# Attention steps in pairs over a ring of three score slots, in a transformer block on eight cores

## The edit

The ring has three slots of two banks (banks 0 to 5). The transposes of a block, and its projections (keys in one bank of the slot, values in the other), each take a turn in it. `claim` waits for whatever last used the slot. The loop goes by pairs of steps: two groups of scores, then the two products of the pair before. VectorE first copies the keys to `k_f` and the values to `V_op`, which frees the slot, and makes the three parts of the keys from the copy. `vT` has two buffers, `probs` has four, and `hid` shares the buffer of `gl`.

```diff
-SLOTS = 2
-PROBS = 3
+SLOTS = 3
+PROBS = 4
...
-TRANSPOSE_AT = {4: 1, 20: 2, 36: 3}
-PROJECT_AT = {5: 1, 22: 2, 38: 3}
+TRANSPOSE_AT = {2: 1, 10: 2, 18: 3}
+PROJECT_AT = {3: 1, 11: 2, 19: 3}
...
+def turns():
+    taken = []
+    for pair in range(STEPS // 2):
+        if pair in TRANSPOSE_AT:
+            taken.append((TRANSPOSES, TRANSPOSE_AT[pair]))
+        if pair in PROJECT_AT:
+            taken.append((PROJECTIONS, PROJECT_AT[pair]))
+        taken += [(SCORES, 2 * pair), (SCORES, 2 * pair + 1)]
+    return taken
+
+TURNS = (turns(), [(SCORES, j) for j in range(STEPS)])
...
+            def claim(p, turn):
+                if turn < SLOTS:
+                    return
+                what, i = TURNS[p][turn - SLOTS]
+                if what == SCORES:
+                    pe.wait_ge(S["exped"], STEPS * p + i + 1)
+                if what == TRANSPOSES:
+                    pe.wait_ge(S["vT_dve"], i + 1)
+                if what == PROJECTIONS:
+                    pe.wait_ge(S["k_kept"], i)
+                    pe.wait_ge(S["v_done"], i + 1)
...
-                if j >= SLOTS:
-                    pe.wait_ge(S["exped"], STEPS * p + j - SLOTS + 1)
+                claim(p, TURNS[p].index((SCORES, j)))
...
             def project(b):
+                claim(0, TURNS[0].index((PROJECTIONS, b)))
                 pe.wait_ge(S["vT_dve"], b + 1)
-                pe.wait_ge(S["k_left"], b)
-                pe.matmul(bank(K_BANK), wk_sb, vT[:, b, :], start=True, stop=True).then_inc(S["k_ps"], 1)
-                values(b, bank(T_BANK))
+                pe.matmul(keys_bank(b), wk_sb, vT[:, b % 2, :], start=True, stop=True).then_inc(S["k_ps"], 1)
+                values(b, values_bank(b))
...
-                for j in range(STEPS + 2):
-                    if p == 0 and j in TRANSPOSE_AT:
-                        transposes(TRANSPOSE_AT[j])
-                    if p == 0 and j in PROJECT_AT:
-                        project(PROJECT_AT[j])
-                    if j < STEPS:
-                        score(p, j)
-                    if j >= 2:
-                        product(p, j - 2)
+                for pair in range(STEPS // 2 + 1):
+                    if pair < STEPS // 2:
+                        if p == 0 and pair in TRANSPOSE_AT:
+                            transposes(TRANSPOSE_AT[pair])
+                        if p == 0 and pair in PROJECT_AT:
+                            project(PROJECT_AT[pair])
+                        score(p, 2 * pair)
+                        score(p, 2 * pair + 1)
+                    if pair:
+                        product(p, 2 * pair - 2)
+                        product(p, 2 * pair - 1)
...
-                dve.tensor_copy(vT[:, b, :], bank(T_BANK)).then_inc(S["vT_dve"], 1)
+                dve.tensor_copy(vT[:, b % 2, :], transposes_bank(b)).then_inc(S["vT_dve"], 1)
                 dve.wait_ge(S["k_ps"], b + 1)
-                dve.tensor_copy(k_parts[:, b, 0, :], bank(K_BANK)).then_inc(S["k_hi"], 1)
+                dve.tensor_copy(k_f[:, :], keys_bank(b)).then_inc(S["k_kept"], 1)
+                keep_values(b, values_bank(b))
+                dve.wait_ge(S["k_kept"], b)
+                dve.tensor_copy(k_parts[:, b, 0, :], k_f[:, :]).then_inc(S["k_hi"], 1)
                 dve.wait_ge(S["k_low"], b)
-                k_left(b, bank(K_BANK))
+                k_left(b, k_f[:, :])
                 dve.wait_ge(S["k_left"], b + 1)
                 dve.tensor_copy(k_parts[:, b, 1, :], rk[:, :]).then_inc(S["k_mid"], 1)
                 k_low(b)
-                keep_values(b, bank(T_BANK))
```

More of the change, by code:

```diff
@@ L51 @@
 ORDER = [(b, g, t) for b in range(NB) for g in range(NG) for t in range(TPB)]
-TRANSPOSE_AT = {4: 1, 20: 2, 36: 3}
-PROJECT_AT = {5: 1, 22: 2, 38: 3}
+TRANSPOSE_AT = {2: 1, 10: 2, 18: 3}
+PROJECT_AT = {3: 1, 11: 2, 19: 3}
 LOG_AT = {2: 1, 18: 2, 34: 3}
+SCORES, TRANSPOSES, PROJECTIONS = range(3)
+def turns():
[8 more added lines that the diff above has]
+TURNS = (turns(), [(SCORES, j) for j in range(STEPS)])
 RSTD, RSTD_1, RSTD_REST = 0, 3, 6
@@ L131, in build @@
         sp_tm = sb("sp_tm", [P, NT, D])
-        vT = sb("vT", [P, NB, BT])
+        vT = sb("vT", [P, 2, BT])
         hT = sb("hT", [P, QT])
@@ L138, in build @@
         sqq = sb("sqq", [P, QT], BF16)
-        rk = sb("rk", [P, BT])
+        rk, k_f = sb("rk", [P, BT]), sb("k_f", [P, BT])
         k_parts = sb("k_parts", [P, NB, PARTS, BT], BF16)
@@ L153, in build @@
         h2_T = sb("h2_T", [P, QT])
-        th, gl, hid = (sb(n, [P, NM, QT]) for n in ("th", "gl", "hid"))
+        th, gl = (sb(n, [P, NM, QT]) for n in ("th", "gl"))
         stat = sb("stat", [P, NT, 6])
@@ L171, in bank, with slot_of, score_slot, transposes_bank @@
             return ps[:, i, :]
-        def score_slot(j):
-            return ps[:, 2 * (j % SLOTS):2 * (j % SLOTS) + 2, :]
-        T_BANK, K_BANK = 4, 5
+        def slot_of(turn):
+            return 2 * (turn % SLOTS)
+        def score_slot(p, j):
+            i = slot_of(TURNS[p].index((SCORES, j)))
+            return ps[:, i:i + 2, :]
+        def transposes_bank(b):
+            return bank(slot_of(TURNS[0].index((TRANSPOSES, b))) if b else 4)
+        def keys_bank(b):
+            return bank(slot_of(TURNS[0].index((PROJECTIONS, b))))
+        def values_bank(b):
+            return bank(slot_of(TURNS[0].index((PROJECTIONS, b))) + 1)
         M_bank = bank(7)
@@ L187, in build @@
         q_hi q_left q_mid q_low qg_ready q_sq k_hi k_left k_mid k_low k_sq nk_ps kmax_ready nq_ps z_ready z_ln
-        bound shift_ready rest_ps gates_sb cb1_ready ffn_ready
+        bound shift_ready rest_ps gates_sb k_kept cb1_ready ffn_ready
         scores exped pv_done o_evac norm wo_ps h2_done h2T_ps h2T_done gate_ps up_ps gate_th
@@ L390, in _ @@
             act.wait_ge(S["rest_ps"], 1)
-            act.activation(mod[:, 2 * D:4 * D + 2], bank(T_BANK)[:, 0:2 * D + 2], ACT.Identity).then_inc(S["gates_sb"], 1)
+            act.activation(mod[:, 2 * D:4 * D + 2], bank(7)[:, 0:2 * D + 2], ACT.Identity).then_inc(S["gates_sb"], 1)
             def attend(p):
@@ L397, in attend @@
                     act.wait_ge(S["scores"], STEPS * p + j + 1)
-                    act.activation(probs[:, j % PROBS, :], score_slot(j), ACT.Exp).then_inc(S["exped"], 1)
+                    act.activation(probs[:, j % PROBS, :], score_slot(p, j), ACT.Exp).then_inc(S["exped"], 1)
                 act.preload_act_table_set("exp_and_others")
@@ L452, in _ @@
             pe.wait_ge(S["v_ready"], 1)
+            def claim(p, turn):
[9 more added lines that the diff above has]
+                    pe.wait_ge(S["v_done"], i + 1)
             def transposes(b):
                 if b:
+                    claim(0, TURNS[0].index((TRANSPOSES, b)))
                     pe.wait_ge(S["v_ready"], 2 * b + 1)
-                    pe.wait_ge(S["v_done"], b)
-                    if b == 1:
-                        pe.wait_ge(S["gates_sb"], 1)
                 else:
@@ L465, in transposes @@
                         pe.wait_ge(S["v_ready"], 2 * b + 2)
-                    to = bank(T_BANK)[:, P * t:P * (t + 1)] if b or t < 2 else bank(6)[:, P * (t - 2):P * (t - 1)]
+                    to = transposes_bank(b)[:, P * t:P * (t + 1)] if b or t < 2 else bank(6)[:, P * (t - 2):P * (t - 1)]
                     ins = pe.transpose(to, sp_tm[:, TPB * b + t, :], ident_sb)
@@ L473, in values @@
                 for t in range(TPB):
-                    ins = pe.matmul(to[:, P * t:P * (t + 1)], vT[:, b, P * t:P * (t + 1)], wv_sb, start=True, stop=True)
+                    ins = pe.matmul(to[:, P * t:P * (t + 1)], vT[:, b % 2, P * t:P * (t + 1)], wv_sb, start=True, stop=True)
                 ins.then_inc(S["v_ps"], 1)
@@ L492, in _ @@
             for i in range(2):
-                pe.matmul(bank(T_BANK)[:, 2 * D + i:2 * D + i + 1], wmod_sb[:, D * (4 + i):D * (5 + i)], silu_b[:, 0:1],
+                pe.matmul(bank(7)[:, 2 * D + i:2 * D + i + 1], wmod_sb[:, D * (4 + i):D * (5 + i)], silu_b[:, 0:1],
                           start=True, stop=True)
-            pe.matmul(bank(T_BANK)[:, 0:2 * D], silu_b[:, :], wmod_sb[:, 2 * D:4 * D], start=True, stop=True)\
+            pe.matmul(bank(7)[:, 0:2 * D], silu_b[:, :], wmod_sb[:, 2 * D:4 * D], start=True, stop=True)\
                 .then_inc(S["rest_ps"], 1)
-            keep_warm(6, bank(7))
+            keep_warm(6, bank(4))
             pe.wait_ge(S["k_low"], 1)
-            keep_warm(8, bank(7))
+            keep_warm(8, bank(4))
             pe.wait_ge(k_st[0], 16 * PARTS)
-            keep_warm(6, bank(7))
+            keep_warm(6, bank(4))
             def score(p, j):
@@ L518, in score @@
                     pe.wait_ge(K_loaded[b][g], 16)
-                if j >= SLOTS:
-                    pe.wait_ge(S["exped"], STEPS * p + j - SLOTS + 1)
+                claim(p, TURNS[p].index((SCORES, j)))
                 for i in range(GH):
                     h = GH * g + i
```

(9 more changed lines are left out.)

## The program it belongs to

```python
def _log_map_approx(x, y):
    y = _project_static(y)          # clip to +-8, x0 = sqrt(1 + |sp|^2 + EPS)
    xy = jnp.minimum(_inner_static(x, y), -(1.0 + EPS))[..., None]
    d = jnp.maximum(jnp.arccosh(jnp.maximum(-xy, 1.0 + EPS)), 0.001)
    dirv = y + xy * x
    dn = jnp.sqrt(jnp.maximum(_inner_static(dirv, dirv), EPS))[..., None]
    return d * dirv / (dn + EPS)
...
v = _log_map_approx(mu, x)
q, k, vv = (heads of v @ Wq.T, v @ Wk.T, v @ Wv.T)
g_x = _dynamic_metric(x, mu, W1, b1, W2, b2)
sc = jnp.einsum('bhqd,bhkd->bhqk', q * gh, k) / jnp.sqrt(jnp.asarray(dh, x.dtype))
at = jax.nn.softmax(sc, axis=-1)
out = jnp.einsum('bhqk,bhkd->bhqd', at, vv).transpose(0, 2, 1, 3).reshape(B, T, d)
out = out @ Wo.T
return _project_static(_project_static(mu) + out * 0.1)
...
mod = (_silu(L0_c) @ L0_wmod).reshape(L0_c.shape[0], 6, 1, -1)   # sa, ca, ga, sb, cb, gb
h = _layernorm(x, axis=-1) * (1 + ca) + sa
x = x + ga * _L0_attn_ref(h, ...)
h = _layernorm(x, axis=-1) * (1 + cb) + sb
x = x + gb * _L0_ffn_ref(h, ...)    # (silu(gate) * up) @ down
```

## Where the time went without the edit

| | before |
|---|---|
| median of three runs | 138.01 us |
| profiled execution, its time | 137.82 us |
| its span, slowest core (of 131.2 to 136.0) | 136.0 us |
| PE busy (TensorE matmul) | 113.9 us, 84% |
| ACT busy (ScalarE) | 78.0 us, 57% |
| DVE busy (VectorE) | 65.4 us, 48% |
| exponentials, 64 of 128x1024 | 65.3 us, mean 1023 ns; idle before them on PE 16.1 us |
| score matmuls, L523, 256 | 38.8 us busy, mean 275 ns |
| product matmuls, L536, 512 | 40.7 us busy, mean 391 ns |
| chain that ended last | PE 66%, DMA 11%, DVE 10% |

### One profiled run, no edit

The page is one execution under the profiler, slowest core; times in us unless marked ns, Lnnn a source line. Parts: engine busy times, 40 slices in busy tenths (PEclk is TensorE's granted clock), DMA queues, the critical chain, the costliest instruction groups (busy, mean ns, idle before and its releaser), DMA issues.

```text
span 136.0 us, 2660 instructions; the slowest of 8 cores (131.2 to 136.0 us)
## 1 busy us (share of the span) xinstructions
PE 113.9 (84%) x1053; PEld 52.4 (39%) x1055; DVE 65.4 (48%) x263; ACT 78.0 (57%) x94; POOL 19.9 (15%) x21
## 2 busy tenths in 40 slices
PE   5649967865559999999999999999999998676930
PEld 2123525522336444455444455444444442231530
DVE  6069378987173963032992142970000201787820
ACT  3010552430653999986699985799999999000400
POOL 8302270006140025000006000000000000022000
PEclk9999999999999999999999999999999999999995
DMA  3999600342699964794328860337200000000010
GB/s 70 177 341 185 108 2 0 103 118 89 138 217 238 212 149 107 216 201 100 112 65 230 210 122 5 116 79 198 75 0 0 0 5 0 0 0 0 5 39 7
DMA packets 9829, 13.74 MB, mean 101 GB/s; under 512 B 952, under 2 KB 7880, under 8 KB 9816
## 3 DMA queue, kind: packets, MB, share of 16 engines
q1 hardware_dynamic: 9528, 13.42, 40.6%
q10 hardware_dynamic: 288, 0.13, 0.4%
HBM read 7.97 MB, written 1.90 MB: 73 GB/s over the span
## 4 chain that ended last, share of the span: by engine, by line
PE 66%; DMA 11%; DVE 10%; POOL 3%; ACT 3%; issue 3%; SPq 1%; ACTq 0%; DVEq 0%
PE ps L536 26%; PE ps L523 25%; DMA wmod_sb<-wmod_dram 5%; PE ps L423 4%; PE ps L416 4%; DMA k_scr<-k_parts 3%; PE ps L546 2%; DMA Q_op<-shift_bf 2%; PE ps L474 2%; ACT probs L398 2%; DVE rec_T L869 1%; PE ps L467 1%; POOL pair_root L317 1%; POOL tail_small L337 1%; PE ps L431 1%
## 5 line engine op out<-in xcount | busy, mean ns | idle before, releaser
L398 ACT ACTIVATE probs<-ps 128x1024 f32<-128x1024 f32 x64 | 65.3, 1023 | 20.7 <-PE ps L523 16.1
L523 PE MATMUL ps<-Q_op,K_op 128*128 128x256 bf16 x256 | 38.8, 275 | 4.2 <-DMA Q_op<-shift_bf 2.1
L536 PE MATMUL ps<-probs,V_op 128*32 128x256 f32 x512 | 40.7, 391 | 0.1
L523 PEld LDWEIGHTS ps<-Q_op,K_op 128*128 128x128 bf16 x256 | 20.3, 97 | 29.3 <-issue 26.4
L423 PE MATMUL ps<-ones_bf 128*128 128x512 bf16 x73 | 21.4, 439 | 4.3 <-DVE ones_bf L627 1.5
L536 PEld LDWEIGHTS ps<-probs,V_op 128*32 128x32 f32 x512 | 10.2, 108 | 13.8 <-issue 13.1
L423 PEld LDWEIGHTS ps<-ones_bf 128*128 128x128 bf16 x75 | 7.7, 110 | 15.4 <-issue 5.1
L864 DVE COPY O_sb<-ps 128x512 f32<-128x512 f32 x2 | 1.4, 692 | 23.4 <-PE ps L536 23.4
L317 POOL TENSOR_TENSOR small<-small,half 128x4 f32<-128x4 f32 x4 | 4.0, 1008 | 41.4 <-DVE small L674 41.4
L337 POOL TENSOR_TENSOR tail_small<-tail_small,half 128x2 f32<-128x2 f32 x1 | 0.8, 801 | 46.3 <-DVE tail_small L885 46.3
L317 POOL TENSOR_TENSOR pair_root<-pair_in,half 128x8 f32<-128x8 f32 x4 | 6.5, 1636 | 4.4 <-DVE pair_in L689 4.4
(11 more groups left out here) (145 smaller groups left out, 100.5 us busy)
## 6 DMA issues: line engine op xcount, KB each, us to landing
K_op<-k_scr SPq DMA_DIRECT2D x16, 288.0 KB
K_op<-ones_bf SPq DMA_DIRECT2D x4, 896.0 KB
k_scr<-k_parts SPq DMA_DIRECT2D x12, 128.0 KB, 1.8
x_tm<-x_dram SPq DMA_DIRECT2D x4, 256.0 KB, 7.9
Q_op<-q_scr SPq DMA_DIRECT2D x3, 144.0 KB
w_att_sb<-w_att_dram SPq DMA_DIRECT2D x2, 128.0 KB, 7.3
wmod_sb<-wmod_dram SPq DMA_DIRECT2D x1, 256.0 KB, 10.0
q_scr<-q_parts SPq DMA_DIRECT2D x3, 64.0 KB
```

The source lines that it names most:

```text
L398: act.activation(probs[:, j % PROBS, :], score_slot(j), ACT.Exp).then_inc(S["exped"], 1)
L523: ins = pe.matmul(score_slot(j)[:, i // 2, QT * (i % 2):QT * (i % 2 + 1)], K_op[:, b, h, P * t:P * (t + 1)], Q_op[:, h, :], start=True, st ...
L536: ins = pe.matmul(sums(g)[32 * i:32 * (i + 1), :], V_op[:, kt, VW * h:VW * h + 32], probs[:, j % PROBS, QT * i:QT * (i + 1)], start=False, ...
```

## Expected

The prediction took TensorE to bound the attention loop, before and after the change. From 138.0 us it took 7.2 for the pairs, added 0.4 for the loop's end and 0.3 for late keys: 131.5 us, range 129.8 to 133.6.

## On the chip

New time over old: 0.9505, so faster.

| | before | after |
|---|---|---|
| median | 138.25 us (137.97 to 138.96, 4 runs) | 132.43 us (130.74 to 133.49, 4 runs) |
| ratio | | 0.9505, 95% interval 0.945 to 0.9561 |
| profiled execution, its time | 137.82 us | 130.74 us |
| its span, slowest core | 136.0 us (core 6) | 128.8 us (core 2) |
| spans of the 8 cores | 131.2 to 136.0 us | 122.9 to 128.8 us |

A forecast was written before the change was run, and what follows sets the result against it.

The forecast's parts named there:

- The price of a change: Attention loop on TensorE: changing matmul kind costs 0.11 us one way, 0.14 the other; pairs take two steps from 2.22 to 1.97 us.
- TensorE stays the limit: Attention loop: ScalarE needs 1.84 us for two steps, TensorE 1.97, so TensorE still sets the pace.
- The third slot lets TensorE run on: Attention loop: with three slots, the exponential that a claim waits for ended about half a microsecond earlier.
- 29 pairs give 7.2 us: Attention loop after the fifth score group's wait: 29 of 32 pairs save 0.25 us each, 7.2 us in all.
- the end takes 0.4 us back: Loop end: the last product waits for an exponential whose scores were followed by one more group, losing 0.4 us.
- The loop's first six steps gain nothing: Loop start: the slowest core's fifth score group waits 1.39 us for a transfer of keys; gains before it are lost.
- Late keys of block 1: Block 1's start: keys reach the store about 1.2 us later and scores are due sooner, costing 0.3 us.
- The feared way to the other side: Attention loop: shared-ring waits at every turn and late keys take all the gain, giving 139 us; chance of slower 0.04.
- Late keys at every block: Start of each block, part of the feared slower case: late keys stop the scores for 3 us.

The follow-up runs named there:

- the kernel with singles: The changed kernel with three slots, shared ring and new VectorE order, but scores and products one by one again: 137.93 us, ratio 0.9999 to the kernel before.

## Looking back

### Why the prediction was right, and the two steps that missed

In its steady part the loop of this kernel keeps TensorE at work without a gap, so its time is the sum of the distances between matmul groups. The change groups the steps in pairs, two groups of score matmuls and then two of products. **The gain comes from TensorE changing half as often between matmuls on the whole array and matmuls in columns of 32: a change there and back costs about 0.25 us, and the loop now makes 32 of them instead of 64.** Two numbers show it. With all else as changed (three slots, shared ring, VectorE's new order) but scores and products one by one, the kernel took 137.93 us, ratio 0.9999 to the kernel before (interval 0.9925 to 1.0074). With the pairs alone, on the old two slots, it took 133.2 us, ratio 0.965 (0.9458 to 0.9842). Both together gave 0.9505.

- **The price of a change.** It was read from the trace of before: a group starts 0.43 us after one of its own kind, but 0.54 or 0.57 us after one of the other kind, so a pair of steps should fall from 2.22 to 1.97 us. It fell to 1.98. The Trainium skill, "TensorEngine Tiling (Array Packing)", section "Tiling Modes", says that changing the tiling mode, and not merely the tile, drains TensorE. A probe at the end of the kernel agrees: turns between whole-array and column groups cost 0.24 us there and back in f32 and 0.22 us in bf16, and turns between bf16 and f32 on the whole array cost nothing.
- **TensorE stays the limit.** Two exponentials back to back take 1.94 us where one takes 1.02, so ScalarE needs about 0.92 us a step, under the 0.99 us of the new one. That held: in the steady loop TensorE waited for no exponential. The Trainium skill, "ScalarE: Activation LUTs", section "What ACT_TABLE_LOAD costs", puts the overlap of back-to-back activations at about 93 ns; the 0.10 us here (2 x 1.02 - 1.94) agree.
- **The third slot lets TensorE run on.** Right, and worth less than the pairs: with two slots every other pair waits 0.22 us (pairs start 1.98 and 2.20 us apart), which made the loop from the seventh score group on 66.05 us instead of 63.40, waits for keys left out. Without pairs it is worth nothing there: 70.39 us with three slots as with two. With two slots the first group of a pair needs an exponential that is long over, the second one that has just ended.
- **29 pairs give 7.2 us, and the end takes 0.4 us back.** Right in sum: 6.8 us expected, 7.0 measured. From the seventh score group to the end the loop fell from 70.39 to 64.08 us, and without the wait for keys it is 63.4 us. The last product follows the last scores 2.21 us later, before 1.72, so 0.49 us came back there. But the last scores now start 0.43 us behind the group before them and not 1.11, so that from the start of the last two score groups to the last product the loop is 0.2 us shorter (2.64 us for 2.83). The 28 pairs before them, at 0.24 us, give the other 6.8 us.
- **The loop's first six steps gain nothing.** This step failed. It was argued from the slowest core of before, which waited 1.39 us for the loads of the second head group; no other core did. Over the eight cores the median of the first six steps fell from 9.86 to 8.79 us. One core's trace had been taken for all. Little of the 1.1 us can be put down to the pairs, though. Before, six of the other seven cores ran about 3 us of these steps at a granted clock of 0.50 (1.2 GHz) and took 9.48 to 9.99 us, and the last one, with neither wait nor low clock, took 8.49 us. After, the two cores with neither took 8.14 and 8.21 us, two that waited for loads (0.71 and 1.18 us) took 8.94 and 9.42 us, and four at 0.50 for some 3 us took 8.76 to 8.86 us. So where neither came in the way the change saved 0.3 us; the rest lies in where waits and low clock fell in these two executions. Whether the change moves them is not shown.
- **Late keys of block 1, put at 0.3 us.** The mechanism was right and the size too small: seven of eight cores wait 0.30 to 2.00 us there, 0.87 us on average over all. Two parts of the change add up. With the new order on VectorE the key stores begin 1.25 us behind the seventh score group, and 0.03 us behind it with the pairs on two slots and the old order: the 1.2 us that were forecast. The first key load is issued 6.5 us behind that group, before 5.4 (means of eight cores). And the scores of block 1, ten groups on, are due after 5 x 1.98 = 9.9 us and no longer after 10 x 1.11 = 11.1. From the first load to the scores due, 5.7 us were left before, 4.7 with the new order on VectorE and scores and products one by one, 5.0 with the pairs and the old order, and 3.4 with both. With either alone one core of eight waited; with both the keys, which took 3.8 to 5.1 us on the cores that waited, came too late on seven. The forecast had left about 3.5 us between the first load and the scores due, but no figure for how long the keys take. Moving 576 KB of weight loads out of the way of the stores changed neither the time from stores to loads (5.1 us, against 5.3) nor, beyond the spread, that of the kernel (132.53 us). What in the queue of transfers sets the arrival of these keys stays open.

The two misses nearly cancel (1.1 us more gain, 0.6 us less), which is why 131.5 us came so close, and that they do is luck; the ratio puts the time at 0.9505 x 138.0 = 131.2 us. The feared way to the other side, TensorE and ScalarE waiting for each other at every turn of the ring, did not happen: in the steady loop TensorE waited for no claimed slot. Late keys at every block did not come either: at blocks 2 and 3 a single core waited, 0.25 us.

### What to carry to other kernels

Read the distance between starts of matmul groups, not their durations or the busy share: a busy TensorE at 100% can still hide the price of changing between the whole array and column tiles. Where two kinds must alternate, batch them, and give the batch one more buffer than it fills at once: with two slots for pairs, 2.6 of the 7.0 us turned into a wait. A faster loop reaches its transfers sooner, so look for the first load that becomes late, and look on all cores. Look at the granted clock of each core too before a difference between two traces is put down to the change.

### What the runs showed of the hardware

- Changing between matmuls on the whole array and in columns of 32 costs 0.11 us one way (0.54 for 0.43) and 0.14 us back (0.57 for 0.43); between bf16 and f32 on the whole array, nothing.
- It shows in the trace as weight loads that don't run ahead: the first load of a group behind a change starts together with its first matmul (96.36 us in both rows of the kernel with singles), with 0.41 us of idle time of the weight loader before it, put down to "issue". Behind transposes on the whole array, where nothing changes, the loads of a score group start 0.11 us ahead of it (80.79 and 80.90 us in the kernel before).
- TensorE's granted clock can be at 1.2 GHz for some 3 us at or soon after the loop's start. In the kernel after, core 2, with 2.8 us of waiting for a transfer before the loop, had 0.53 of full from 34.9 to 38.5 us, and its first four score groups took 3.56 us; core 0, with 1.5 us of waiting, had 1.00. The length of the wait alone does not decide it: in the kernel before, core 0 waited 2.9 us, started its first two score groups at 1.00 and had 0.53 from 34.75 to 38.4 us, 1.7 us into the loop.
- What that costs depends on what it meets. The loop of core 2 after took 73.41 us with 1.19 us of waiting for keys, that of core 0 72.23 with 0.61, so it cost some 0.6 us there. Before, the first six steps took 9.48 to 9.99 us on the six cores with such a stretch and 8.49 us on the one with neither it nor a wait for loads, so 1.0 to 1.5 us.
- From 50 to 100 us TensorE was busy for 48.1 us or more on every core of the kernels before and after, and the granted clock was 1.00 on all of them.
